# Two small operations on the layer-norm moments move from VectorE to GpSimd in a two-layer graph kernel

### Which function is being tuned?

```python
def _layernorm(x, axis=-1, eps=1e-5):
    m = jnp.mean(x, axis=axis, keepdims=True)
    v = jnp.var(x, axis=axis, keepdims=True)
    return (x - m) / jnp.sqrt(v + eps)
...
h = jnp.maximum(_layernorm(x), 0.0)
x = x + masked_attention(h, adj, Wq, bq, Wk, bk, Wv, bv)     # 8 heads of 64
h = jnp.maximum(_layernorm(x), 0.0)
x = x + (norm_adj @ (h @ weight) + bias)
```

### What does the change do?

The two VectorE operations behind the moments (variance plus constant; mean with its sign turned) leave VectorE. GpSimd does both at the head of its own `rstd`, as a `tensor_scalar` each, first the mean and then the variance, after a wait for the four moments; its power operation and the product with the mean follow as before. A new semaphore, `pool_gate`, takes an increment between the wait and the first operation. It holds for both normalisations and all 32 batches (64 times).

```diff
-        dve_gate = sem("dve_gate")
+        dve_gate, pool_gate = sem("dve_gate"), sem("pool_gate")
...
                     nc.vector.bn_aggr(ln[n]["mv"][:, t], ln[n]["stats"][:, t]).then_inc(moments_done[n], 1)
-                dve.wait_ge(moments_done[n], TB * (b + 1))
-                nc.vector.scalar_tensor_tensor(ln[n]["var"][:], ln[n]["mv"][:, :, 1], EPS, ln[n]["mv"][:, :, 1],
-                                               ALU.add, ALU.max).then_inc(var_done[n], 1)
-                nc.vector.scalar_tensor_tensor(ln[n]["mv"][:, :, 0], ln[n]["mv"][:, :, 0], -2.0, ln[n]["mv"][:, :, 0],
-                                               ALU.mult, ALU.add).then_inc(nmean_done[n], 1)
-
...
             def rstd(n, b):
+                pool.wait_ge(moments_done[n], TB * (b + 1))
+                nc.gpsimd.sem_inc(pool_gate, 1)
+                nc.gpsimd.tensor_scalar(ln[n]["mv"][:, :, 0], ln[n]["mv"][:, :, 0], -1.0, None, ALU.mult).then_inc(nmean_done[n], 1)
+                nc.gpsimd.tensor_scalar(ln[n]["var"][:], ln[n]["mv"][:, :, 1], EPS, None, ALU.add).then_inc(var_done[n], 1)
                 pool.wait_ge(var_done[n], b + 1)
                 nc.gpsimd.tensor_tensor(ln[n]["rstd"][:], ln[n]["var"][:], half[:], ALU.pow).then_inc(rstd_done[n], 1)
```

### What does the profiler show before the change?

The page is one execution under the profiler, slowest core; times in us unless marked ns, Lnnn a source line. Parts: engine busy times, 40 slices in busy tenths (PEclk is TensorE's granted clock), DMA queues, the critical chain, the costliest instruction groups (busy, mean ns, idle before and its releaser), DMA issues.

```text
span 2945.5 us, 58953 instructions
## 1 busy us (share of the span) xinstructions
PE 2881.1 (98%) x16400; PEld 2501.2 (85%) x16400; DVE 2553.5 (87%) x5497; ACT 2224.4 (76%) x4116; POOL 1904.7 (65%) x1123
## 2 busy tenths in 40 slices
PE   6899999999999999999999999999999999999997
PEld 5788888888888888888888888888888888888885
DVE  6988888888888888888888888888888888888884
ACT  5777777877777777777777778777777777777773
POOL 1567666666666666656676666676666666566763
PEclk9999999999999999999999999999999999999998
DMA  5656655665656665656666556656566656566662
GB/s 151 164 144 158 156 146 145 159 157 145 163 143 153 154 163 143 156 148 152 153 159 154 146 146 158 157 146 164 143 153 155 162 142 155 148 152 153 148 153 66
DMA packets 374716, 442.68 MB, mean 150 GB/s; under 512 B 44176, under 2 KB 306320, under 8 KB 374672
## 3 DMA queue, kind: packets, MB, share of 16 engines
q1 hardware_dynamic: 374672, 442.15, 59.7%
HBM read 72.88 MB, written 33.55 MB: 36 GB/s over the span
## 4 chain that ended last, share of the span: by engine, by line
PE 90%; DVE 3%; DMA 2%; SPq 2%; issue 2%; ACT 1%; POOL 1%; DVEq 0%; ACTq 0%; POOLq 0%
PE group_bank L424 56%; PE score_bank L480 15%; PE o_bank L504 15%; PE o_bank L514 2%; PE group_bank L468 2%; DMA KS<-KS 1%; SPq L369 1%; DVE blocks L775 1%; DVE score_bank L765 1%; SPq L360 0%; POOL PTLO L1008 0%; DVE stats L818 0%; DVE KS L742 0%; DVE hT L750 0%; ACT hn L630 0%
## 5 line engine op out<-in xcount | busy, mean ns | idle before, releaser
L1008 POOL TENSOR_TENSOR PTLO<-PTLO,PTHI 128x1024 fp32r<-128x1024 f32 x512 | 1231.1, 2404 | 749.6 <-ACT PTHI L612 749.1
L605 ACT ACTIVATE score_bank<-score_bank,nmin 128x512 f32<-128x512 f32 x1024 | 678.2, 662 | 415.8 <-DVE nmin L765 403.6
L765 DVE CUSTOM_DVE_ANT_0 score_bank<-score_bank,mask 128x512 f32<-128x512 f32 x1024 | 711.0, 694 | 238.5 <-PE score_bank L480 225.9
L775 DVE STREAM_TRANSPOSE blocks<-score_bank 128x512 f32<-128x512 f32 x1024 | 727.9, 711 | 61.7 <-ACT score_bank L605 58.9
L480 PE MATMUL score_bank<-KS,QS 128*128 128x512 f32 x2048 | 654.8, 401 | 24.3 <-DVE blocks L775 13.2
L504 PE MATMUL o_bank<-PTHI,VS 128*128 128x256 f32 x2048 | 539.7, 286 | 8.0 <-POOL PTLO L1008 7.8
L612 ACT CAST PTHI<-PTLO 128x1024 fp32r<-128x1024 f32 x512 | 536.8, 1048 | 12.4 <-DMA PTLO<-blocks 5.6
L504 PE MATMUL o_bank<-PTLO,VS 128*128 128x256 f32 x2048 | 530.9, 281 | 0.0
L504 PEld LDWEIGHTS o_bank<-PTHI,VS 128*128 128x128 f32 x2048 | 387.6, 189 | 43.2 <-POOL PTLO L1008 6.2
L504 PEld LDWEIGHTS o_bank<-PTLO,VS 128*128 128x128 f32 x2048 | 386.3, 189 | 31.7
L424 PE MATMUL group_bank<-AT,H 128*128 128x512 f32 x1524 | 401.0, 399 | 10.0 <-DVE H L959 9.7
(11 more groups left out here) (78 smaller groups left out, 3431.7 us busy)
## 6 DMA issues: line engine op xcount, KB each, us to landing
PTLO<-blocks SPq DMA_DIRECT2D x2048, 128.0 KB, 2.7
KS<-KS SPq DMA_DIRECT2D x256, 256.0 KB, 4.1
hn<-in_x_dram SPq DMA_DIRECT2D x128, 256.0 KB, 4.2
acc<-in_x_dram SPq DMA_DIRECT2D x128, 256.0 KB, 2.9
out_dram<-res SPq DMA_DIRECT2D x128, 256.0 KB, 2.6
blocks<-in_L_gnn_Wk_dram SPq DMA_DIRECT2D x1, 1024.0 KB, 7.7
res<-in_L_gnn_Wq_dram SPq DMA_DIRECT2D x1, 1024.0 KB, 10.0
acc<-in_adj_dram SPq DMA_DIRECT2D x1, 1024.0 KB, 12.2
```

Of the source, the lines that this page charges most:

```text
L605: nc.scalar.activation(scores[:], scores[:], ACT.Exp, scale=-1.0, bias=nmin[:, h, i:i + 1], accum_out=sums[:, h, i:i + 1]).then_inc(exp_do ...
L765: nc.vector.tensor_tensor_reduce(scores[:], scores[:], mask[:, i], 1.0, 3.4e38, ALU.add, ALU.min, nmin[:, h, i:i + 1]).then_inc(masked, 1)
L775: nc.vector.transpose(to[:, :, :, i % 2], score_bank[score_place(m)][:].rearrange("p (j c b) -> p b j c", j=TB, b=4)).then_inc(turned, 1)
L1008: nc.gpsimd.tensor_tensor(PTLO[:, k % 4], PTLO[:, k % 4].bitcast(F32), PTHI[:, k % 2].rearrange("p m q r -> p q m r").bitcast(F32), ALU.su ...
```

### How long did it take before?

| | |
|---|---|
| time, median of 3 runs | 2949.87 us (2949.4 to 2952.0) |
| profiled execution: time, span | 2947.26 us, 2945.5 us |
| busy TensorE / VectorE / ScalarE / GpSimd | 98% / 87% / 76% / 65% |
| granted TensorE clock, mean | 0.993 |
| chain that ended last, by engine | TensorE 90%, VectorE 3%, GpSimd 0% |
| VectorE, line 827, 64 instructions of 128x4 | 11.8 us busy in all |
| VectorE, line 829, 64 instructions of 128x4 | 10.0 us busy in all |
| TensorE's weight loads of line 480 waiting for the turned scores | 16.3 us in all, 26 times |

### What was expected?

TensorE, busy 98% of the span, was taken as the bound. The sum was 2949.9 + 6.5 (slot 9 stalls) + 0.5 (exposed chains at both ends), about 2957 us, 8 times in 10 between 2949.5 and 2963.

### What happened to the run time?

New time over old: 1.0053, so slower.

The kernel takes 2964.35 us after the change (median of 6 runs, 2963.56 to 2967.63) against 2950.61 us before (median of 6, 2947.47 to 2952.91): 13.7 us slower, ratio 1.0053 with a 95% interval of 1.0042 to 1.0063. By its interval the difference lies between 12.4 and 18.6 us. The profiled execution took 2967.63 us and is the longest of its six; its span of 2965.5 us stands beside a span of 2945.5 us, so a difference of the two traces' totals holds some 6 us that the medians don't.

The account below looks back on a forecast made before the run.

Parts of the forecast that it names:

- VectorE's relief is worth nothing: VectorE behind its moments: losing 64 pairs of small operations, 11.8 + 10.0 us busy time, counts nothing; no TensorE wait tied there.
- the size of the delay: GpSimd, slots 7 to 9: moments to power takes 0.50 to 0.60 us, so power, product and PTLO come 0.23 to 0.33 us later.
- The margin: Slot 9 weight load behind the PTLO: 0.15 us apart, some 0.08 semaphore's way, leaving about 0.07 us before TensorE stalls.
- Nothing later in the batch absorbs it: TensorE after slot 9: nothing later in the batch makes up the stall of 0.16 to 0.26 us.
- Once in each of 31 batches: TensorE at slot 9's weight load: a stall of 0.16 to 0.26 us per batch, 5 to 8 us over 31 batches.
- Normalisation 0 has room: Normalisation 0: later product costs nothing in the middle batches; ScalarE waited for it only twice, at start and end.
- The two exposed chains cost 0.25 us each: Normalisation 0 at the kernel's start and end, where ScalarE waits for the product: 0.25 us added each, 0.5 in the sum.

### Why was the prediction wrong?

The forecast was 2957 us, slower, by a TensorE stall once per batch, with 2963 us as the top of the range. The measured 2964.35 us is above it: the direction and the place were right, the size was not.

- Main cause of the outcome. GpSimd's two operations stand ahead of the one PTLO per batch that TensorE uses soonest. That PTLO ended 0.15 us before TensorE's weight load for it; now it ends 0.57 us later relative to the moments, and TensorE idles 0.40 us at that load in 30 batches. The interval between batches grew from 89.39 to 89.83 us, which over 30 batches is 13.2 of the 13.7 us measured. With the operations moved in normalisation 1 alone the kernel lost 13.0 us, in normalisation 0 alone 0.2 us; with VectorE's work untouched and two useless operations of the same size on GpSimd in that place it lost 16.1 us.
- "VectorE's relief is worth nothing": right as far as the traces tell. VectorE's busy time fell by 16 us and its masking in that slot starts about 0.33 us earlier relative to TensorE's weight loads (0.40 us after the start of the x9 load group instead of 0.73), and TensorE gained nothing by it: its weight loads for the scores waited 17.1 us in all for VectorE's turned blocks, and 16.3 us before.
- The step that failed is the size of the delay. The forecast had two operations of 0.15 to 0.20 us each, 0.08 us in front and 0.08 us behind, and gave 0.50 to 0.60 us from the moments to the power; these terms add up to 0.46 to 0.56 us, so the sum was a little off as well, to the high side. It was 0.83 us: 0.20 + 0.32 + 0.31. The first operation started 0.20 us behind the moments, not 0.08. The increment of the gate semaphore stands between the wait and the operation there, and with the gate and two useless operations put in front of the power it was likewise 0.19 us, where the power had started after 0.08; no run has the operation without the increment, so the increment as the reason is argued and not shown. The starts then follow one another by 0.32 and 0.31 us. The forecast had sized a small operation by one pair, GpSimd's 128x4 product and the PTLO that began 0.15 us after it; the two are not of the same kind, and the PTLO doesn't wait for the product's result, as the power does for the variance. The delay against before was thus 0.56 us and not 0.23 to 0.33.
- The page Perfetto Trace Analysis of the Trainium skill says (GPSIMD Engine Instruction) to time GpSimd's instructions by the spacing of consecutive starts and not by the reported duration. This trace agrees: the two operations are reported with 0.24 and 0.23 us and stand 0.31 to 0.32 us apart.
- The margin (what the PTLO could be late before TensorE stalls) was taken as 0.07 us, from a semaphore's way of 0.08 us between other engines. The weight load now starts 0.06 us after the PTLO's end, so the margin was 0.15 - 0.06 = 0.09 us: right enough. The corrected sum is 0.57 - 0.09 = 0.48 us a batch, against 0.47 us read from the loads' starts (1.96 against 1.49 us) and 0.44 us that stays in the interval between batches.
- "Nothing later in the batch absorbs it": right to within 0.03 us, 0.44 of 0.47 us. "Once in each of 31 batches": in 30 of them, as the first has no stall there.
- "Normalisation 0 has room": right. Moved alone it changed the time by 0.2 us, inside an interval of 0.1% to either side.
- "The two exposed chains cost 0.25 us each": at the start the power came 0.55 us later behind the moments (0.83 against 0.28), at the end the apply started 0.6 us later, yet from the last moments to the last instruction it is 33.4 us in both traces. This term was small either way.
- Left open: with the variance alone on GpSimd the stall was 0.14 us, as the same sum gives, but the kernel lost 9.9 us where the stalls make 3.6. In its trace, 1.9 us of the rest is a lower clock level of TensorE at the start, and 1.7 us are waits for the DMA that moves an operand of the scores (KS), in single batches; each kernel was traced once, and no run shows whether either comes with the kernel or with the execution. In the comparison of the change itself the regular part is 13.2 us of a difference that lies between 12.4 and 18.6 us, so a few microseconds of this kind can be in it too.

### What carries over to other kernels?

Before work is moved to an engine with idle time, look at what stands directly behind it in that engine's program, and compare its end with the start of the instruction that consumes it: here the room was 0.09 us, though the engine was busy only 65% of the time and no wait was shown. Size a small operation on such an engine by the spacing of starts between two operations of the same kind, and count the gate or wait instructions that come along. A delay of half a microsecond in a loop of 31 batches is a half per cent when the engine that is held up is the one that is 98% busy.

### What did the runs show of the hardware?

- On GpSimd a 128x4 `tensor_scalar` behind another of its kind, with no result passed between them, started 0.30 to 0.32 us after it; a power operation that waits for the second one's result started 0.31 us after it, one that doesn't 0.19 us. On VectorE the two operations that they replaced started 0.08 us apart.
- With an increment of a semaphore between GpSimd's wait and its first operation, that operation started 0.19 to 0.20 us behind the releasing end, in the kernel after, with the useless operations and with the variance alone; the power, without an increment in front, started 0.08 us behind it. The operations differ too, so the 0.11 us can't be put down to the increment alone.
- The first twelve pieces of K (128x512) took 3.00 us in the kernel before and 5.10 us in the kernel after:

```profile
17.92 3.00 PE L424 MATMUL group_bank<-hT,WK 128*128 128x512 f32 x12 [1.08 <-DVE hT L750]
18.42 5.10 PE L424 MATMUL group_bank<-hT,WK 128*128 128x512 f32 x12 [1.08 <-DVE hT L750]
57.95 1.49 PE L424 MATMUL group_bank<-hT,WK 128*128 128x512 f32 x3
```

The slow ones start 0.43 us apart, the fast ones 0.23 us. The third row is of the kernel after, in a stretch (57.2 to 60.4 us) with a granted clock of 0.50, and there too such pieces start 0.43 us apart. So the twelve slow pieces ran at the lower of TensorE's two levels (1.2 GHz). The profile prints a granted clock of 1.00 for both stretches, but its first record of the clock stands at 17.27 us in the kernel before and at 22.96 us in the kernel after, and the pieces become fast at 22.8 us. Directly before them TensorE was idle for 1.08 us in both. The pieces took 3.0 us in two of the seven traces (before, and normalisation 0 alone) and 4.8 to 5.2 us in five, where the first record of the clock stands between 21.2 and 23.0 us. Whether this comes with the kernel or with the execution no run shows; it is a reason not to read small changes from the totals of two single traces.
